# Layer 0 attention with keys on partitions, the maxima carried as rows of the contraction, and the division by the totals moved to the outputs

## The diff under test

- Scores are made twice. Once with queries on partitions, only for their maxima (now maxima over each 16 keys, then one over 31 of these). Once with keys on partitions, from which the exponential writes probabilities directly in the layout that the product with V takes; nothing is turned.
- The maxima reach the second product as rows of the contraction: GpSimd splits them into a high and a low part, TensorE turns them, and VectorE adds them to spare rows of the transposed queries; the keys' matching rows hold minus one (or zero), set in the projection stage. For that the fourth share of each head is no longer a low part, so the queries have three shares, and VectorE's split writes half as many elements.
- V has a column of ones, so totals come out of the product with V as a 17th row. The last 16 keys have a V of their own, zero elsewhere. For each two groups ScalarE copies the outputs, TensorE turns them to tokens on partitions, VectorE inverts the totals and multiplies, and GpSimd adds the two softmaxes' parts. The staging copies are gone.
- The output stage turns the outputs and contracts over two chunks of 128 where it took four padded ones.
- The loop over groups is unrolled: 38 steps of four units.

The projection stage, cut:

```diff
                     high = parts[:, s % 2, :, 0:2, :] if s < query_steps else parts[:, s % 2, :, 0:4:2, :]
+                    if s in (query_steps, query_steps + 1):
+                        for j in range(2):
+                            kind = minus[:, int(s % 2 and j), :].rearrange("p (h d) -> p h d", h=1)
+                            act.copy(parts[:, s % 2, j * HEADS:(j + 1) * HEADS, 3, :], kind.broadcast_to([P, HEADS, H0]))
...
-                    high, low = (of[:, :, 0:2, :], of[:, :, 2:4, :]) if s < query_steps else (of[:, :, 0:4:2, :], of[:, :, 1:4:2, :])
-                    dve.tensor_tensor(low, head[:, s % 4, :, :].rearrange("p h (a d) -> p h a d", a=1).broadcast_to(
-                        [P, rows, 2, H0]), high.bitcast(F32), ALU.subtract).then_inc(low_done, 1)
+                    low = 2 if s < query_steps else 1
+                    dve.tensor_tensor(of[:, :, low, :], head[:, s % 4, :, :], of[:, :, 0, :].bitcast(F32),
+                                      ALU.subtract).then_inc(low_done, 1)
```

The attention stage after (what it takes the place of is in the kernel above):

```diff
+        coarse = st.sbuf("coarse", [P, 2, GROUP, 2, sixteens])
+        top = st.sbuf("top", [P, 2, GROUP, 2])
+        shift = st.sbuf("shift", [P, 2, 2, P], F32R)
+        prob_t = st.sbuf("prob_t", [P, slots, KT, 2 * P])
+        o_parts = st.sbuf("o_parts", [P, 2, 2, 2 * P])
+        inverse = st.sbuf("inverse", [P, 2, 4, 4])
+        scaled = st.sbuf("scaled", [P, 2, 4, 4 * H0])
+        score_bank = st.banks("score", 3)
+        turned_bank = st.banks("turned", 2)
+        shift_bank, = st.banks("shift", 1)
+        o_bank, = st.banks("o", 1)
+        o_turned_bank, = st.banks("o_turned", 1)
+        (cleared, scores_ready, coarse_done, top_done, shift_high, shift_set, shift_turned, q_shifted, turned_ready, exp_done,
+         pv_ready, o_kept, o_turned, inverse_done, o_scaled, added) = st.sems(
+            "cleared", "scores_ready", "coarse_done", "top_done", "shift_high", "shift_set", "shift_turned", "q_shifted",
+            "turned_ready", "exp_done", "pv_ready", "o_kept", "o_turned", "inverse_done", "o_scaled", "added")
+
+        def rows(j):
+            return slice(j * width, (j + 1) * width)
+
+        def is_group(g):
+            return 0 <= g < groups
+
+        def quad_at(step, back):
+
+            quad = (step - back - 1) // 2
+            return quad if (step - back) % 2 and 0 <= quad < quads else None
+
+        steps = range(groups + 6)
+            @block.tensor
+            def _(pe):
+                def scores(g, u):
+                    n, j, q = 4 * g + u, (u + 1) % 2, u // 2
+                    wait_for(pe, coarse_done, n - 2)
+                    pe.matmul(score_bank[n % 3][:], m.q0_t[rows(j), g, q * P:(q + 1) * P], m.k0_t[rows(j), g, :],
+                              start=True, stop=True).then_inc(scores_ready, 1)
+
+                def turned_scores(g, u):
+                    n, j, half = 4 * g + u, u % 2, u // 2
+                    if u == 0:
+                        pe.wait_ge(q_shifted, g + 1)
+                    wait_for(pe, exp_done, n - 1)
+                    for key in range(2):
+                        first = (2 * half + key) * P
+                        last = pe.matmul(turned_bank[u % 2][:, key * 2 * P:(key + 1) * 2 * P],
+                                         m.k0_t[rows(j), g, first:first + P], m.q0_t[rows(j), g, :], start=True, stop=True)
+                    last.then_inc(turned_ready, 1)
+
+                def values(quad, n):
+
+                    if n == 0:
+                        pe.wait_ge(exp_done, 8 * (quad + 1))
+                        wait_for(pe, o_kept, quad)
+                    last_keys = n == KT
+                    for h in range(4):
+                        group, j = 2 * quad + h // 2, h % 2
+                        keys = KT - 1 if last_keys else n
+                        v = m.v0_last[:, GROUP * group + j, :] if last_keys else m.v0[:, n, GROUP * group + j, :]
+                        at = slice(2 * P, 4 * P) if last_keys else slice(0, 2 * P)
+                        last = pe.matmul(o_bank[h * V0:h * V0 + H0 + 1, at], v,
+                                         prob_t[:, (4 * quad + h) % slots, keys, :], start=(n in (0, KT)),
+                                         stop=(n in (KT - 1, KT)), tile_position=(0, h * V0))
+                    if last_keys:
+                        last.then_inc(pv_ready, 1)
+
+                def shifts(g):
+                    pe.wait_ge(shift_set, g + 1)
+                    wait_for(pe, q_shifted, g)
+                    for q in range(2):
+                        last = pe.transpose(shift_bank[:, q * P:(q + 1) * P], shift[:, g % 2, q, :].bitcast(F32), m.ident[:])
+                    last.then_inc(shift_turned, 1)
+
+                def turn_outputs(quad):
+                    pe.wait_ge(o_kept, quad + 1)
+                    wait_for(pe, o_scaled, quad)
+                    for n in range(4):
+                        last = pe.transpose(o_turned_bank[:, n * P:(n + 1) * P],
+                                            o_parts[:, quad % 2, n // 2, n % 2 * P:(n % 2 + 1) * P], m.ident[:])
+                    last.then_inc(o_turned, 1)
+
+                pe.wait_ge(cleared, 1)
+                for i in steps:
+                    for u in range(4):
+                        if is_group(i):
+                            scores(i, u)
+                        if is_group(i - 2):
+                            turned_scores(i - 2, u)
+                        if u == 1 and is_group(i - 1):
+                            shifts(i - 1)
+                        if u == 0 and quad_at(i, 5) is not None:
+                            turn_outputs(quad_at(i, 5))
+                        if u > 0 and quad_at(i, 3) is not None:
+                            values(quad_at(i, 3), u - 1)
+                        if u < 2 and quad_at(i, 4) is not None:
+                            values(quad_at(i, 4), u + 3)
+
+            @block.scalar
+            def _(act):
+                for i in steps:
+                    g = i - 2
+                    for u in range(4):
+                        if is_group(g):
+                            j, half = u % 2, u // 2
+                            if u == 0:
+                                wait_for(act, pv_ready, g // 2 - 1)
+                            act.wait_ge(turned_ready, 4 * g + u + 1)
+                            act.activation(prob_t[:, (2 * g + j) % slots, 2 * half:2 * half + 2, :],
+                                           turned_bank[u % 2][:].rearrange("p (n t) -> p n t", n=2), ACT.Exp,
+                                           scale=scale).then_inc(exp_done, 1)
+                        quad = quad_at(i, 4)
+                        if u == 2 and quad is not None:
+                            act.wait_ge(pv_ready, quad + 1)
+                            wait_for(act, o_turned, quad - 1)
+                            act.copy(o_parts[:, quad % 2, :, :], o_bank[:].rearrange("p (n t) -> p n t", n=2)
+                                     ).then_inc(o_kept, 1)
+
+            @block.vector
+            def _(dve):
+                def largest(g, u):
+                    n, j, q = 4 * g + u, (u + 1) % 2, u // 2
+                    if u == 0:
+                        wait_for(dve, shift_set, g - 1)
+                    dve.wait_ge(scores_ready, n + 1)
+                    dve.tensor_reduce(coarse[:, g % 2, j, q, :], score_bank[n % 3][:].rearrange("p (s k) -> p s k", k=LAST_KEYS),
+                                      AX_X, ALU.max).then_inc(coarse_done, 1)
+
+                def shift_queries(g):
+                    dve.wait_ge(shift_turned, g + 1)
+                    queries = m.q0_t[:, g, :]
+                    dve.tensor_tensor(queries, queries.bitcast(F32), shift_bank[:, 0:2 * P], ALU.add).then_inc(q_shifted, 1)
+
+                def scale_outputs(quad):
+                    of = o_turned_bank[:].rearrange("p (n h r) -> p n h r", n=4, h=4)
+                    dve.wait_ge(o_turned, quad + 1)
+                    wait_for(dve, added, quad - 1)
+                    inverse_of = inverse[:, quad % 2, :, :]
+                    dve.reciprocal(inverse_of, of[:, :, :, H0]).then_inc(inverse_done, 1)
+                    dve.wait_ge(inverse_done, quad + 1)
+                    dve.tensor_tensor(scaled[:, quad % 2, :, :].rearrange("p n (h d) -> p n h d", h=4), of[:, :, :, 0:H0],
+                                      inverse_of.rearrange("p n (h a) -> p n h a", a=1).broadcast_to([P, 4, 4, H0]),
+                                      ALU.mult).then_inc(o_scaled, 1)
+
+                dve.memset(o_bank[:], 0.0).then_inc(cleared, 1)
+                for i in steps:
+                    for u in range(4):
+                        if is_group(i):
+                            largest(i, u)
+                        if u == 1 and quad_at(i, 5) is not None:
+                            scale_outputs(quad_at(i, 5))
+                        if u == 2 and is_group(i - 1):
```

(160 more changed lines are left out.)

53 lines of the change are left out of this document (19 added, 34 removed).

## What the kernel has to compute

```python
def _attn(q, k, v):
    s = jnp.einsum('bhqd,bhkd->bhqk', q, k) * SCALE
    p = jax.nn.softmax(s, axis=-1)
    return jnp.einsum('bhqk,bhkd->bhqd', p, v)
q = _ln((x @ Wq + bq).reshape(b, s1, H, HD), qn_w, qn_b)
...
ctx = _attn(qT, kT, vT)                 # 496 keys
ctx_dca = _attn(qT, k_dcaT, v_dcaT)     # the last 16 keys
ctx = ctx + DCA_WEIGHT * ctx_dca        # DCA_WEIGHT = 1.0
return ctx @ Wo + bo
```

## Where the time went without the edit

| what | before |
|---|---|
| time, median of 3 runs | 2336.49 us (2335.48 to 2339.5) |
| the profiled execution's own time | 2341.23 us |
| its span | 2339.4 us |
| TensorE busy (matmul) | 2069.6 us, 88% |
| VectorE busy | 1555.0 us, 66% |
| ScalarE busy | 1248.2 us, 53% |
| GpSimd busy | 801.0 us, 34% |
| first and last probability instruction of layer 0 | 104.5 and 291.0 us |

### One profiled run, no edit

How to read it: one execution, slowest core, us unless ns; L and a number is a source line. 1 busy time by engine, 2 the same in 40 slices (tenths; PEclk the granted TensorE clock), 3 DMA queues, 4 the chain that set the end, 5 groups by cost and what they waited for, 6 DMA issues and landing times. The chain is left out here.

```text
span 2339.4 us, 44802 instructions
## 1 busy us (share of the span) xinstructions
PE 2069.6 (88%) x13047; PEld 1769.7 (76%) x13047; DVE 1555.0 (66%) x4486; ACT 1248.2 (53%) x3126; POOL 801.0 (34%) x1400
## 2 busy tenths in 40 slices
PE   5698879799999995899999878788769999987998
PEld 3454467578999992699999767777658999986887
DVE  6699857766788884788888742111147888885665
ACT  4699933656766662566666312222216666653332
POOL 4433310203333320333433176665613333311221
PEclk9789989899999997799999888898979999997999
DMA  1157020102211204000000147776740000004331
GB/s 64 37 111 205 1 90 1 68 3 93 75 65 59 74 19 147 5 2 0 0 0 1 45 137 207 204 204 189 208 165 22 21 20 16 18 9 120 110 110 52
DMA packets 132903, 174.08 MB, mean 74 GB/s; under 512 B 43868, under 2 KB 99140, under 8 KB 130088
## 3 DMA queue, kind: packets, MB, share of 16 engines
q1 hardware_dynamic: 121704, 140.27, 20.7%
q0 software_dynamic: 10656, 29.11, 3.9%
q10 hardware_dynamic: 416, 3.15, 0.3%
HBM read 155.57 MB, written 36.83 MB: 82 GB/s over the span
## 5 line engine op out<-in xcount | busy, mean ns | idle before, releaser
L2548 DVE COPY l2f_x_t<-bank 128x256 f32<-128x256 f32 x111 | 47.1, 424 | 273.5 <-PE bank L2278 145.2
L1292 ACT ACTIVATE l0a_prob<-bank,l0a_shift 128x496 f32<-128x496 f32 (+1 forms) x256 | 161.0, 1158 | 2.4 <-DVE l0a_shift L1316 2.3
L723 ACT ACTIVATE l1a_prob<-l1a_masked,l1a_shift,l1a_q_scale 128x512 f32<-128x512 f32 x128 | 104.5, 816 | 75.3 <-DVE l1a_shift L781 73.2
L2423 POOL DMA_INDIRECT l2f_x_rows_of<-l2f_x_rows,l2f_table x111 | 108.1, 974 | 90.0 <-remote 34.4
L2290 PE MATMUL bank<-l2f_x_t,l2f_w 128*128 128x128 f32 x888 | 129.0, 293 | 9.6 <-issue 9.5
L2379 ACT ACTIVATE l2f_h<-bank 128x128 f32<-128x128 f32 x111 | 30.8, 277 | 198.1 <-PE bank L2290 101.9
L723 ACT ACTIVATE l2a_prob<-l2a_masked,l2a_shift 128x512 f32<-128x512 f32 x128 | 92.7, 724 | 78.5 <-DVE l2a_shift L785 75.7
L723 ACT ACTIVATE l3a_prob<-l3a_masked,l3a_shift 128x512 f32<-128x512 f32 x128 | 92.8, 725 | 78.1 <-DVE l3a_shift L785 75.2
L2290 PEld LDWEIGHTS bank<-l2f_x_t,l2f_w 128*128 128x128 f32 x888 | 118.7, 208 | 12.6 <-issue 12.5
L2428 POOL DMA_INDIRECT l2f_y_rows<-l2f_y,l2f_target x111 | 110.6, 996 | 41.2 <-issue 33.7
L1292 ACT ACTIVATION_READ_ACCUMULATOR l0a_prob<-bank,l0a_shift 128x1 f32 x256 | 124.3, 889 | 0.0
(11 more groups left out here) (590 smaller groups left out, 7753.2 us busy)
## 6 DMA issues: line engine op xcount, KB each, us to landing
l2f_w<-w_rows SPq DMA_DIRECT2D x111, 304.0 KB
l1a_side<-rms SPq DMA_DIRECT2D x16, 1024.0 KB, 4.8
w_rows<-in_l2f_w SPq DMA_DIRECT2D x4, 2048.0 KB
l2f_hots<-l2f_y_rows SPq DMA_DIRECT2D x8, 768.0 KB, 11.2
l3f_raw<-in_l3f_w SPq DMA_DIRECT2D x24, 256.0 KB, 3.9
l3f_mix<-shares SPq DMA_DIRECT2D x16, 384.0 KB, 3.6
l2f_w_rest<-in_l2f_w SPq DMA_DIRECT2D x111, 48.0 KB
w_rows<-in_l2f_w SPq DMA_DIRECT2D x8, 512.0 KB
```

The lines of the kernel that those rows point to most:

```text
L723: act.activation(prob[:, unit, :], masked[:, unit, :], ACT.Exp, bias=shift[:, unit:unit + 1], scale=q_scale[:, slot, t:t + 1] if qk_norm e ...
L1292: last = act.activation(prob[:, at, q, first:end], score_bank[at % 2 * 2 + q][:, first:end], ACT.Exp, bias=shift[:, at, q, part:part + 1], ...
L2423: pool.indirect_dma_start(x_rows_of[:, b % of.X_SLOTS, :], None, x_rows, bass.IndirectOffsetOnAxis(table[:, b:b + 1], 0)).then_inc(gathere ...
L2548: dve.tensor_copy(x_t[:, b % 2, :], turn_bank[b % 2][:, 0:D]).then_inc(x_kept, 1)
```

## Timing with the edit

The edit saved 1.8% of the run time.

| | before | after |
|---|---|---|
| time, median of 4 runs each | 2335.98 us (2330.53 to 2339.5) | 2294.51 us (2290.98 to 2296.19) |
| ratio, with its 95% interval | | 0.9823 (0.9800 to 0.9845) |
| span of the profiled execution | 2339.4 us | 2292.6 us |
| projection and what is ahead of it, ends at | 100.9 us | 100.2 us |
| attention stage | 100.9 to 294.7, 193.8 us | 100.2 to 253.4, 153.2 us |

The kernel became 41.5 us faster. In the two profiled executions the difference is 46.8 us (that of before, at 2341.23 us, ran 5 us over its median), of which 40.6 us lie in the attention stage, 3.8 in the output stage and 0.7 in the projection; 1.7 us are spread over the rest, which the change doesn't touch.

The account below looks back on a forecast made before the run. It took ScalarE as attention's limit before, TensorE with VectorE after. Gains of 25 us in attention, 5 in the projection and 3 in the output stage, put as about 34, gave 2301 us, range 2270 to 2323.

Parts of the forecast that it names:

- ScalarE sets the pace of before: Layer 0's attention before: ScalarE, busy 40.00 of 40.00 us, is the limit, at 5.7 us per group of two.
- After, TensorE and VectorE bound it, at 4.5 us per group: Attention after: TensorE (4.0 to 5.2 us per group) with VectorE (3.3 to 3.8) takes over as limit; 144 us for 32.
- The chain of maxima adds idle time: Attention after: VectorE's last maximum, GpSimd's four operations and TensorE's turn precede the next group's third score matmul, adding idle time.
- Filling, draining and half clock: 10 and 8 us: Attention after: 10 us for filling and draining, 8 us because the stage begins at half clock.
- The stage of before as 187 us: Layer 0's attention before, about 104 to 291 us, taken as 187 us; 162 after, so 25 us gained.
- The projection: 5 us: Projection: halving VectorE's split of 1024 elements saves up to 8 us, against added small operations and value writes; 5 net.
- The output stage: 3 us: Output stage: half the products but new turns, 3 us gained.
- Slower, if the clock stayed at 0.50: Attention: maxima chain waits over 2.5 us per group, half clock for much of it; 7 us per group, about 2355; slower 0.06.

## Looking back

### Why the prediction was right

It forecast 2301 us, 35 us less than before, in a range of 2270 to 2323; the kernel took 2294.51, 41.5 less. The direction and the place were right. Its parts were 25 us for the attention stage, 5 for the projection and 3 for the output stage, 33 together, which it put as about 34.

The main cause: in the attention stage before, ScalarE (100% busy) and VectorE (96%) were both at their limit, and the change takes work off both. With work taken off both in the kernel before, it gained 26.1 us, where ScalarE's alone gave 9.9 and VectorE's alone nothing. The change also takes away TensorE's turns of the probabilities, and what that is worth by itself was not measured. Together a group of two heads takes 4.31 us in place of 5.71. That is 1.40 us times 32 groups, 44.8 us; filling and draining took 15.4 us where they had taken 11.2, so the stage lost 40.6.

Point by point:

- **ScalarE sets the pace of before.** This was half of it, and it is the step that failed as an account, though not in the sum. With ScalarE alone lightened (one exponential over 512 keys in place of one over 496 and one over 16) the kernel before gained 9.9 us; with VectorE alone lightened (the maximum over 16 keys) it gained nothing; with both it gained 26.1. (The kernels with one exponential leave out the separate softmax of the last 16 keys.) The prediction read the 40.00 of 40 us of ScalarE and passed over the 38.38 of VectorE beside it. The sum did not rest on this reading: the pace of before was taken from the trace (5.7 us a group), and after was priced for all three engines. VectorE is relieved too: its two multiplications per head are gone, against an addition to the queries and a share of the output work. It is busy 33.02 of 40 us at the faster pace, 3.6 us per group, where the prediction had 3.3 to 3.8. ScalarE is busy 24.51 of 40, 2.6 us per group; it had 2.7. The Trainium skill, in "Perfetto Trace Analysis", section Identifying the Most-Contended Engine, says to optimize the engine with the highest occupancy first. Here that was ScalarE, and the runs bear it out only in part: 9.9 of the 26.1 us came from ScalarE alone, as VectorE stood at 96%.
- **After, TensorE and VectorE bound it, at 4.5 us per group.** It is TensorE for the most part, at 4.31 us. A group is four units, each a score matmul and two matmuls with keys on partitions; five units of every eight have four value products as well, and where nothing else stands between these go by at TensorE's rate, 0.99 us. TensorE is busy 35.88 of 40 us, VectorE 33.02. Of 8.61 us for two groups TensorE stands still for about 0.9, 0.64 waiting for VectorE's addition to the queries and 0.23 for GpSimd. The estimate was 0.19 us too long, 6 us over the stage.
- **The chain of maxima adds idle time.** It does. Without GpSimd's part of it the kernel took 2283.9 us, 10.6 less than after; in the steady part that costs 0.15 us per group. The other part, TensorE's wait for VectorE to add the maxima to the queries, stayed: 10.4 us with the chain and 10.1 without GpSimd's part. No run took it away.
- **Filling, draining and half clock: 10 and 8 us.** 16 times 8.61 us are 137.8 of the stage's 153.2, so these took 15.4 us.
- **The stage of before as 187 us.** It lasts 193.8 us from its first instruction to the output stage, since the last pairs' turns and value products run on behind the last exponential. These 7 us, the 6 of the pace and the 3 of the filling make the 16 us between the 25 forecast for the stage and the 40.6 measured.
- **The projection: 5 us.** This term missed: 0.7 us. It took VectorE as nearly full in that stage, and VectorE was busy 34.9 of 40 us from 40 to 80 us but only 4.3 of 20 from 80 to 100. VectorE's split did shrink from 1308 to 769 ns, and VectorE's busy time between 27 and 100 us fell from 49.05 to 44.86 us, but the added operations ahead of the loop put the first step back by 0.9 us, and in the loop VectorE waited 8.2 us for the projection's product where it had waited 4.2: its time was not the whole of the limit.
- **The output stage: 3 us.** Measured 3.8.
- **Slower, if the clock stayed at 0.50.** It did not: 0.50 until about 120 us and 1.00 from 124 us on until the stage's end, and the chain came nowhere near the 2.5 us per group of that case. Its 2355 us fit 7 us per group for two thirds of the groups; for all 32 its own terms give about 2381. How near the lower clock was is seen in two kernels that add work to after. With the exponentials doubled the granted clock stayed at 0.83 through the stage and 25.5 of the 41.5 us were gone, with ScalarE busy 84%; with VectorE's multiplications put back it was 0.86 and 39 us were gone. Both losses lay in the ranges expected of a full engine, and over the stage neither engine was full; at full clock alone, VectorE was busy 9.29 of 10 us in the second and two groups took 9.95 us.

What stays open: how much of the gain is TensorE's. Before with both engines lightened takes 9.48 us per two groups with TensorE at 99% by its records and ScalarE at 100%; after takes 8.61. No run took the turns of the probabilities away alone.

### What to carry to other kernels

When two engines stand within a few per cent of full in a stretch, price a change by what it takes off the second of them too: relieving the fuller one alone buys only the distance to the other. Test it on the kernel before with two small edits and their combination; adding work to the kernel after can move TensorE's clock, and the time then answers another question. Look at the granted clock of the stretch before a matching total is taken as support.

### What the runs showed of the hardware

- TensorE's granted clock was not the same in kernels that give TensorE the same matmuls. In this stage it was 1.00 from 124 us on in after, and from 120 us with the maxima's way through GpSimd left out, 0.83 with the exponentials doubled and 0.86 with VectorE's multiplications put back, with matmuls at half and at full speed (1.2 and 2.4 GHz) a few us apart, although TensorE's records filled 93% and 84% of the time. The Trainium skill, "TensorE: Matmul & The Clock Gate", section HAM oscillation, describes a kernel whose waits between bursts of matmuls bring the half clock back each time. The two traces agree in that the half clock comes back over and over. Which of TensorE's waits did it, no run here shows: with the exponentials doubled it stood 0.70 us per two groups waiting for an exponential, and after stands as often for 0.64 us, waiting for VectorE's addition, at a clock of 1.00.
- A set of four value products side by side took 0.63 us with 17 columns of V and 0.64 with 32 (1.05 at half clock).
- A maximum over each 16 of 512 columns from PSUM, which writes 32 numbers per partition, took 689 ns; the one over 496 columns that writes a single number took 666 ns in the mean of before.
- Overlapped durations mislead: before, ScalarE's copy of a turned bank has a mean of 1269 ns and the reading of a total 889 ns, while in the kernel before with one exponential over 512 keys, where ScalarE has some idle time, the same copy has 594 and the reading 199.
